# Expert stage of a decoder kernel: pairs of 128-row tiles, held expert numbers, three blocks of sequences

## The chip, the cores and the metric

The kernel runs on one core of one Trainium2 chip. The metric is device time of one execution in microseconds (us), and the median of several runs counts. Below, TensorE is PE in the rows, VectorE is DVE, ScalarE is ACT, GpSimd is POOL and SyncE is SP.

## What is computed

A decoder of two layers works on `x` of 32 sequences x 256 rows x 256 columns. The change touches the last layer's mixture of experts alone, with the routing ahead of it: for each of the 8192 rows a gate picks two of eight experts, each expert is two products with a bias and a relu between them, and the two results are added with the gate's scores.

```python
def _L1_ffn_ref(x, gate_w, gate_b, w1, b1, w2, b2):
    ...
    xf = x.reshape(b * t, d)
    scores = xf @ gate_w + gate_b
    topk_s, topk_i = jax.lax.top_k(scores, TOP_K)
    ...
    comb = jnp.zeros_like(scores).at[jnp.arange(n)[:, None], topk_i].add(topk_s)
    h = jnp.maximum(jnp.einsum('nd,edh->neh', xf, w1) + b1, 0.0)
    eo = jnp.einsum('neh,ehd->ned', h, w2) + b2
    out = jnp.einsum('ne,ned->nd', comb, eo)
    return out.reshape(b, t, d)
...
x = x + _L1_ffn_ref(_layernorm(x, axis=-1), L1_ffn_gate_w, L1_ffn_gate_b, L1_ffn_w1, L1_ffn_b1, L1_ffn_w2, L1_ffn_b2)
```

## The kernel before

Every stage is a program of its own for each engine, written out in order, with semaphores between the engines; nothing reorders it. The last two stages matter here.

**Routing pass** (`cross_pass`, to about 2397 us of the profile). It goes through the 32 sequences one after the other. For each it computes the gate on the normalized rows, and GpSimd scatters each row twice into the DRAM tensor `xs_d`, which has a region for each expert. The sequences are in two **blocks** of 22 and 10. Behind the last sequence of a block VectorE builds that block's tables (`tables`, lines 2062 to 2103): how many tiles each expert fills, and for each tile the expert's number (`ex.expert`) and the first row of the tile in `xs_d` (`ex.row`). SyncE then writes zeros behind each expert's rows (`pad`, eight transfers).

**Expert stage** (`experts_phase`, 2400 us to the end). A **tile** is 256 rows (`ex.TILE`), all of one expert: 51 tiles for the first block, 27 for the second. For tile m, in this order:

- SyncE loads the row number from the table (`value_load`, line 2273) and issues the transfer of the rows into `xs` (line 2276), five tiles ahead;
- TensorE transposes them (`xT`, result `d_T`), ScalarE and VectorE split the result into a high and a low part (`d_xh` line 2344, `d_xl` line 2374);
- `up`: TensorE loads the expert's number (line 2471) and runs 12 matmuls (line 2464, result `d_U`), three for each of two 128-row halves t and two chunks c, with weights addressed by that number;
- `add_b1`: VectorE loads the number (line 2379) and adds the bias (`d_up`, line 2383);
- `hT`: TensorE transposes that (`d_H`), ScalarE and VectorE make the relu in two parts (`d_hh` line 2350, `d_hl` line 2388);
- `down`: TensorE loads the number again, 12 matmuls (`d_O`); `add_b2`: VectorE loads the number again (line 2393), adds the bias (`d_eo`, line 2397), and SyncE stores the result in `eo_d`.

TensorE's order is hT(m), xT(m+2), up(m+1), down(m); VectorE's is h_low(m), x_low(m+2), add_b1(m+1), add_b2(m). A `value_load` shows in the trace as TENSOR_LOAD (the number into a register), FUSED_REGOPS and SEQ_ASSERT (the check of its range), on the queue of the engine that runs it (DVEq, PEldq, SPq).

**Merging.** When all tiles of a block are stored, GpSimd gathers the two results of each row, four indirect transfers for a sequence (`d_pick`, line 2331), and VectorE adds them with the gate's scores (`merge`: twice `d_x` line 2406, twice `d_y` line 2410); SyncE stores the result. The merges of the first block stand in VectorE's order behind tiles of the second (`ready_after`); those of the second block stand behind the last tile. The gathers run at most three sequences ahead of the merges.

Of the kernel before, what the change touches and what calls it, by code (L numbers as in the profile page):

```python
# [27 lines left out]
ALU = mybir.AluOpType  # L28
# [1066 lines left out]
class Dispatch:  # L1095

    def __init__(self, nc, ctx, B, S, NE, D):
        T = S // P
        sb = lambda name, shape, dt=F32: ctx.enter_context(nc.sbuf_tensor("e_" + name, shape, dt))  # L1100
        self.BLOCKS = (B - B // 3, B // 3)
        self.NE, self.TILE = NE, 2 * P
        most = max(self.BLOCKS) * S
        self.region = most + self.TILE
        self.stride = NE * self.region + (NE - 1) * self.TILE
# [586 lines left out]
def cross_pass(nc, a, x4_d, w, ex):  # L1692
# [6 lines left out]
    with ExitStack() as ctx:  # L1699
# [73 lines left out]
        def _(sync):  # L1773
# [18 lines left out]
            for k in range(NB_):  # L1792
                at, spare = ex.base[k] + NE * ex.region, (NE - 1) * ex.TILE
                sync.dma_start(ex.xs_d[at:at + spare, :].rearrange("(n p) d -> p n d", p=P),
                               zero[:, :].unsqueeze(1).broadcast_to([P, spare // P, D])).then_inc(dummies_zero, 16)
            def pad(k):
                sync.wait_ge(pads_ready, k + 1)
                for e in range(NE):
                    row = sync.value_load(pad_row[k][0:1, e:e + 1], min_val=0, max_val=ex.xs_d.shape[0] - ex.TILE)
                    sync.dma_start(ex.xs_d[bass.ds(row, ex.TILE), :].rearrange("(n p) d -> p n d", p=P),  # L1800
# [412 lines left out]
def experts_phase(nc, out, ex, D):  # L2213

    NE = ex.NE
    C, T = D // P, ex.TILE // P
    B = sum(ex.BLOCKS)
    ROWS = ex.xs_d.shape[0]
    TILES = [(k, j) for k, n in enumerate(ex.tiles) for j in range(n)]
    N = len(TILES)  # L2220
    XR, ER, GR = 6, 3, 3
    with ExitStack() as ctx:  # L2222
# [34 lines left out]
        first = [sum(ex.tiles[:k]) for k in range(len(ex.tiles))]  # L2257
# [12 lines left out]
        def _(sync):  # L2270
            def load(m):
                k, j = TILES[m]
                row = sync.value_load(ex.row[k][0:1, j:j + 1], min_val=0, max_val=ROWS - ex.TILE)
                if m >= XR:
                    sync.wait_ge(xT_psum, m - XR + 1)
                sync.dma_start(xs[m % XR][:, :, :], ex.xs_d[bass.ds(row, ex.TILE), :]
                               .rearrange("(t p) d -> p t d", p=P)).then_inc(xs_loaded[m % XR], 16)

            def store(m):
                k, j = TILES[m]  # L2280
                sync.wait_ge(eo_ready, m + 1)
                sync.dma_start(ex.eo_d[k][j * ex.TILE:(j + 1) * ex.TILE, :].rearrange("(t p) d -> p t d", p=P),
# [34 lines left out]
        def _(pool):  # L2317
# [3 lines left out]
            for k, n in enumerate(ex.BLOCKS):  # L2321
                done = first[k] + ex.tiles[k]
# [46 lines left out]
        def _(dve):  # L2369
# [6 lines left out]

            def add_b1(m):
# [13 lines left out]
            def add_b2(m):  # L2391
                k, j = TILES[m]
# [4 lines left out]
                v.tensor_tensor(eo[m % ER][:, :, :], halves(OB[m % 2]),  # L2397
                                b2[:, bass.ds(e, 1), :].broadcast_to([P, T, D]), ALU.add).then_inc(eo_ready, 1)
# [39 lines left out]
        def _(pe):  # L2438
# [9 lines left out]
            def xT(m):  # L2448
                pe.wait_ge(xs_loaded[m % XR], 16 * (m // XR + 1))
# [19 lines left out]
            def expert_of(m):  # L2469
                k, j = TILES[m]  # L2470
                return pe.value_load(ex.expert[k][0:1, j:j + 1], min_val=0, max_val=NE - 1)

            def up(m):
                e = expert_of(m)
# [3 lines left out]
                product(UB[m % 2], xh[m % 2], xl[m % 2], 0, e).then_inc(up_psum, 1)  # L2478

            def down(m):  # L2480
                e = expert_of(m)
# [3 lines left out]
                product(OB[m % 2], hh[m % 2], hl[m % 2], 1, e).then_inc(out_psum, 1)  # L2485

            pe.wait_ge(consts, 2)
            xT(0)
# [59 lines left out]
```

## Time and profile before

| what | us |
|---|---|
| median of 3 runs | 2826.81 |
| lowest and highest run | 2825.91 and 2835.41 |
| the profiled execution, its own time | 2832.51 |
| its span | 2830.8 |
| routing pass ends, expert stage begins | about 2400 |
| first result `d_eo` | 2440.65 |
| last result `d_eo` | 2767.59 |

The rows below are of the profiled execution; their times count from the start of its span. In a timeline the first number is the start, the second the duration, both in us, and in brackets stands how long the engine was idle ahead and who ended that.

### The profile page before, as it was taken

How to read it: one execution, taken by the hardware profiler on the slowest of the kernel's cores; microseconds unless marked ns; L12 is line 12 of the kernel's file. 1: busy time of each engine (PE TensorE's matmuls, PEld its weight loads, DVE VectorE, ACT ScalarE, POOL GpSimd, SP SyncE). 2: the span in 40 equal slices, each digit the busy share in tenths (PEclk: the TensorE clock that was granted, in tenths of full speed). 3: DMA queues.
4: the chain of work that ended last, by engine and by line, in shares of the span. 5: the costliest groups of instructions: out<-in, count | busy, mean ns of one | idle time of the engine just before them, and what ended most of it. 6: DMA issues, size and time to landing. Idle time of an engine off the chain costs nothing. (4 is left out here: it accounts for less than half of the span.)

```text
span 2830.8 us, 49241 instructions
## 1 busy us (share of the span) xinstructions
PE 2372.9 (84%) x16164; PEld 1860.8 (66%) x16164; DVE 1970.3 (70%) x4760; ACT 1441.5 (51%) x2778; POOL 1330.7 (47%) x1248
## 2 busy tenths in 40 slices
PE   5888888669999758999999999986999895699870
PEld 3666666459999635656656565655888784699770
DVE  4888888655656347888888888773777775567772
ACT  3666666345555336777777777763443341222220
POOL 5777777554443254534445354411666564000565
PEclk9999999879999978999999899998999998799995
DMA  2222221162212000100001000003333233544784
GB/s 70 60 73 63 65 71 53 49 165 67 93 55 70 21 22 19 35 27 31 27 31 35 27 31 27 23 23 101 105 101 105 94 126 113 166 140 139 243 283 152
DMA packets 208169, 226.68 MB, mean 80 GB/s; under 512 B 32255, under 2 KB 194049, under 8 KB 207665
## 3 DMA queue, kind: packets, MB, share of 16 engines
q1 hardware_dynamic: 186064, 175.05, 19.6%
q0 software_dynamic: 20480, 46.39, 5.2%
q8 instruction: 136, 2.23, 0.3%
q10 hardware_dynamic: 1376, 2.10, 0.2%
q14 instruction: 113, 0.92, 0.1%
HBM read 131.99 MB, written 95.49 MB: 80 GB/s over the span
## 5 line engine op out<-in xcount | busy, mean ns | idle before, releaser
L1326 POOL TENSOR_TENSOR f_hm<-f_hm,f_mhalf 128x64 f32<-128x64 f32 x32 | 347.4, 10855 | 2.7
L1506 DVE TENSOR_REDUCE f_nm<-f_raw 128x4 f32<-128x1024 f32 x256 | 311.8, 1218 | 33.1 <-PE f_raw L1627 32.8
L1399 ACT ACTIVATE f_PT<-f_sco 128x1024 f32<-128x1024 f32 x256 | 262.7, 1026 | 80.8 <-PE f_sco L1645 78.0
L2331 POOL DMA_INDIRECT d_pick<-expert_out,e_out_slots x128 | 130.9, 1023 | 292.2 <-DMA expert_out<-d_eo 234.7
L2350 ACT ACTIVATE d_hh<-d_H 128x512 fp32r<-128x512 f32 x78 | 46.6, 598 | 251.2 <-PE d_H L2444 251.2
L895 ACT ACTIVATE b_hT<-b_H,b_b1r 128x512 f32<-128x512 f32 x128 | 88.3, 690 | 163.4 <-PE b_H L1024 148.4
L1627 PE MATMUL f_raw<-f_k4T,f_q4T 64*128 64x256 f32 x1024 | 139.6, 353 | 37.4 <-DVE f_nm L1506 36.5
L1627 PEld LDWEIGHTS f_raw<-f_k4T,f_q4T 64*128 64x128 f32 x1024 | 83.7, 202 | 104.8 <-DVE f_nm L1506 54.0
L1864 POOL DMA_INDIRECT expert_in<-g_xm,e_slots x128 | 129.6, 1013 | 39.7 <-issue 37.0
L1039 PE MATMUL b_O<-b_w2l,b_hTh 128*128 128x256 f32 x512 | 145.8, 285 | 0.0
L1039 PE MATMUL b_O<-b_w2h,b_hTh 128*128 128x256 f32 x512 | 144.8, 283 | 0.0
L1039 PE MATMUL b_O<-b_w2h,b_hTl 128*128 128x256 f32 x512 | 143.6, 280 | 0.0
L849 POOL DMA_INDIRECT x_scratch<-b_y,b_idx x64 | 69.4, 1085 | 144.1 <-DVE b_y L972 128.2
L1645 PE MATMUL f_sco<-f_q4T,f_k4T 64*128 64x256 f32 x1024 | 124.2, 323 | 10.7 <-ACT f_PT L1399 7.4
L662 PE MATMUL a_bank<-a_w,a_xnT 128*128 128x512 f32 x256 | 127.4, 623 | 5.2 <-ACT a_xnT L392 3.4
L957 DVE TENSOR_TENSOR b_hTl<-b_hT,b_hTh 128x512 fp32r<-128x512 f32 x128 | 88.2, 690 | 61.7 <-ACT b_hTh L897 60.6
L1324 POOL TENSOR_SCALAR f_hm<-f_hm 128x64 f32<-128x64 f32 x32 | 16.8, 526 | 230.1 <-DVE f_hm L1470 230.1
L2464 PE MATMUL d_O<-d_w2l,d_hh 128*128 x312 | 91.5, 293 | 28.8 <-DVE d_hl L2388 28.8
L1317 POOL TENSOR_SCALAR f_rs<-f_mv 128x2 f32<-128x2 f32 x32 | 7.1, 220 | 231.1 <-DVE f_mv L1456 231.1
L2464 PE MATMUL d_U<-d_w1l,d_xh 128*128 x312 | 96.4, 309 | 18.4 <-DVE d_xl L2374 18.2
L1024 PE MATMUL b_H<-b_xTh,b_w1l 128*128 128x512 f32 x256 | 102.8, 402 | 2.5 <-DVE b_xTl L942 2.5
L1645 PEld LDWEIGHTS f_sco<-f_q4T,f_k4T 64*128 64x128 f32 x1024 | 85.7, 203 | 27.1 <-ACT f_PT L1399 12.5
(364 smaller groups left out, 7704.3 us busy)
## 6 DMA issues: line engine op xcount, KB each, us to landing
d_xs<-expert_in SPq DMA_DIRECT2D x78, 256.0 KB, 3.0
expert_out<-d_eo SPq DMA_DIRECT2D x78, 256.0 KB, 2.1
x_scratch<-a_x SPq DMA_DIRECT2D x64, 256.0 KB, 2.2
b_w<-in_L_ffn_W_dram SPq DMA_DIRECT2D x16, 1024.0 KB, 5.6
a_x<-in_x_dram SPq DMA_DIRECT2D x32, 256.0 KB, 3.7
a_cx<-in_ctx_dram SPq DMA_DIRECT2D x32, 256.0 KB, 3.1
f_x<-x_scratch SPq DMA_DIRECT2D x32, 256.0 KB, 2.7
f_xr<-x_scratch SPq DMA_DIRECT2D x32, 256.0 KB, 2.7
```

Source lines behind the costliest of these rows:

```text
L662: last = t_.matmul(bank_of(part)[:, :], xnT[b % 2][:, c, t * P:(t + 1) * P], w[:, c, 0:2 * D], start=c == 0, stop=c == C - 1)
L895: s.activation(hT[f % 4][:, :], HB[f % 4][:, :], ACT.Gelu, bias=b1r[:, e, f:f + 1], scale=RATIO).then_inc(hidden, 1)
L1024: last = t_.matmul(HB[f % 4][:, :], w[e % 2][:, c, cols], x[:, c, :], start=m == 0, stop=m == len(products) - 1)
L1039: last = t_.matmul(OB[t // 2][:, t % 2 * D:(t % 2 + 1) * D], h[:, f, cols], w[e % 2][:, f, :], start=f == 0 and m == 0, stop=f == FC - 1 a ...
L1326: g.tensor_tensor(hm[b % 2][:, :], hm[b % 2][:, :], mhalf[:, :], ALU.pow).then_inc(hroot, 1)
L1399: s.activation(PT[n % 3][:, t, :, :], heads(SCO), ACT.Exp, scale=float(DH) ** -0.5).then_inc(probs_ready, 1)
L1506: v.tensor_reduce(nm[:, t, g * HG:(g + 1) * HG], heads(RAW), AX.X, ALU.max, negate=True)\
L1627: last = t_.matmul(heads(RAW)[:, place(h), :], q4T[b % 3][at, h // 2, t * P:(t + 1) * P], k4T[b % 3][at, h // 2, :], start=True, stop=True)
L1645: last = t_.matmul(heads(SCO)[:, place(h), :], k4T[b % 3][at, h // 2, t * P:(t + 1) * P], q4T[b % 3][at, h // 2, :], start=True, stop=True)
L1864: g.indirect_dma_start(ex.xs_d, bass.IndirectOffsetOnAxis(ap=ex.slots[:, b, t, k:k + 1], axis=0), xm[b % 3][:, t, :], None, bounds_check=e ...
L2331: g.indirect_dma_start(pick[b % GR][:, t, c, :], None, ex.eo_d[k], bass.IndirectOffsetOnAxis(ap=ex.out_slots[:, b, t, c:c + 1], axis=0), b ...
L2464: last = t_.matmul(halves(bank)[:, t, :], x[:, c, t * P:(t + 1) * P], y_[:, bass.ds(e, 1), c, :].rearrange("p o d -> p (o d)"), start=c == ...
```

## The change

- **Tiles and pairs.** `ex.TILE` becomes 128 rows. The stage works on **pairs** of tiles that follow one another in the table (`PAIRS`); the two tiles of a pair may belong to two experts. A pair has the size of the former tile, and the buffers keep theirs. SyncE loads two row numbers and issues two transfers for a pair.
- **Expert numbers.** VectorE loads both numbers of a pair ahead of `add_b1` and keeps them for `add_b2`. `add_b1` and `add_b2` become two operations of 256 columns each, with a bias row each. TensorE keeps its numbers from `up` to `down`; it loads one of the next pair between the two halves of `up`, and one of the pair behind that between the halves of `down`.
- **Blocks.** Three of 16, 10 and 6 sequences in place of two of 22 and 10, so three tables and three rounds of pads. They have 72, 48 and 32 tiles, 36, 24 and 16 pairs. Merges stand behind every 1.5 pairs, from the fourth pair behind a block's last on; what is left then stands behind the last pair.

```diff
-        self.BLOCKS = (B - B // 3, B // 3)
-        self.NE, self.TILE = NE, 2 * P
+        self.BLOCKS = (B // 2, B // 2 - B // 5, B // 5)
+        self.NE, self.TILE, self.PAD = NE, P, 2 * P
...
-        self.tiles = [2 * n * S // self.TILE + NE - 1 for n in self.BLOCKS]
+        self.tiles = [2 * ((2 * n * S // self.TILE + NE) // 2) for n in self.BLOCKS]
...
-                if k + 1 < len(ex.BLOCKS):
-                    ready_after.append(first[k + 1] + 2 + b * (ex.tiles[k + 1] - 3) // n)
-                else:
-                    ready_after.append(N)
+                after = ready_after[-1] + 1.5 if ready_after else 0
+                ready_after.append(min(N, max(after, sum(pairs[:k + 1]) + 3)))
+        ready_after = [int(m) for m in ready_after]
...
             def load(m):
-                k, j = TILES[m]
-                row = sync.value_load(ex.row[k][0:1, j:j + 1], min_val=0, max_val=ROWS - ex.TILE)
+                k, j = PAIRS[m]
                 if m >= XR:
                     sync.wait_ge(xT_psum, m - XR + 1)
-                sync.dma_start(xs[m % XR][:, :, :], ex.xs_d[bass.ds(row, ex.TILE), :]
-                               .rearrange("(t p) d -> p t d", p=P)).then_inc(xs_loaded[m % XR], 16)
+                for t in range(T):
+                    row = sync.value_load(ex.row[k][0:1, j + t:j + t + 1], min_val=0, max_val=ROWS - ex.TILE)
+                    sync.dma_start(xs[m % XR][:, t, :], ex.xs_d[bass.ds(row, ex.TILE), :]).then_inc(xs_loaded[m % XR], 16)
...
             def add_b1(m):
-                k, j = TILES[m]
-                e = dve.value_load(ex.expert[k][0:1, j:j + 1], min_val=0, max_val=NE - 1)
+                es = held[m] = experts_of(m)
                 dve.wait_ge(up_psum, m + 1)
...
-                v.tensor_tensor(up_sb[m % 2][:, :, :], halves(UB[m % 2]),
-                                b1[:, bass.ds(e, 1), :].broadcast_to([P, T, D]), ALU.add).then_inc(up_ready, 1)
+                for t, e in enumerate(es):
+                    last = v.tensor_tensor(up_sb[m % 2][:, t, :], halves(UB[m % 2])[:, t, :],
+                                           b1[:, bass.ds(e, 1), :].rearrange("p o d -> p (o d)"), ALU.add)
+                last.then_inc(up_ready, 1)
...
             def add_b2(m):
-                k, j = TILES[m]
-                e = dve.value_load(ex.expert[k][0:1, j:j + 1], min_val=0, max_val=NE - 1)
+                es = held.pop(m)
...
-            def product(bank, high, low, n, e):
-                for t in range(T):
+            def product(bank, high, low, n, m, next_value):
+                for t in range(T):
+                    e = held[m, t]
+                    if t == 1:
+                        hold(*next_value)
                     for c in range(C):
...
             def up(m):
-                e = expert_of(m)
                 pe.wait_ge(xT_ready, m + 1)
...
-                product(UB[m % 2], xh[m % 2], xl[m % 2], 0, e).then_inc(up_psum, 1)
+                product(UB[m % 2], xh[m % 2], xl[m % 2], 0, m, (m + 1, 0)).then_inc(up_psum, 1)
...
             def down(m):
-                e = expert_of(m)
                 pe.wait_ge(hT_ready, m + 1)
...
-                product(OB[m % 2], hh[m % 2], hl[m % 2], 1, e).then_inc(out_psum, 1)
+                product(OB[m % 2], hh[m % 2], hl[m % 2], 1, m, (m + 2, 1)).then_inc(out_psum, 1)
```

VectorE, one round of the loop without a merge, before (ISA x2 behind a load is its check; the ISA or REGISTER_ALU ahead of an operation works out the address of the bias):

```order
L2374 TENSOR_TENSOR d_xl<-d_T,d_xh 128x512
L2379 TENSOR_LOAD e_expert
L2379 ISA x2
L2383 ISA
L2383 TENSOR_TENSOR d_up<-d_U,d_b 128x512
L2393 TENSOR_LOAD e_expert
L2393 ISA x2
L2397 ISA
L2397 TENSOR_TENSOR d_eo<-d_O,d_b 128x512
```

The same place now, up to the first half of `d_eo`; the other half follows:

```order
L2373 TENSOR_TENSOR d_xl<-d_T,d_xh 128x512
L2380 TENSOR_LOAD e_expert
L2380 ISA x2
L2380 TENSOR_LOAD e_expert
L2380 ISA x2
L2388 ISA
L2388 TENSOR_TENSOR d_up<-d_U,d_b 128x256
L2388 ISA
L2388 TENSOR_TENSOR d_up<-d_U,d_b 128x256
L2403 REGISTER_ALU
L2403 TENSOR_TENSOR d_eo<-d_O,d_b 128x256
```

The load that stood ahead of `d_eo` now stands ahead of `d_up`, behind the other one.

TensorE, the down product, from its load of the number on, before:

```order
L2471 TENSOR_LOAD e_expert
L2471 ISA x2
L2464 ISA
L2464 MATMUL d_O<-d_w2l,d_hh 128x256
L2464 REGISTER_ALU
L2464 MATMUL d_O<-d_w2h,d_hl 128x256
L2464 MATMUL d_O<-d_w2h,d_hh 128x256
L2464 ISA
L2464 MATMUL d_O<-d_w2l,d_hh 128x256
L2464 REGISTER_ALU
L2464 MATMUL d_O<-d_w2h,d_hl 128x256
L2464 MATMUL d_O<-d_w2h,d_hh 128x256
```

The down product now, from the second chunk of its first half on:

```order
L2481 REGISTER_ALU
L2481 MATMUL d_O<-d_w2l,d_hh 128x256
L2481 REGISTER_ALU
L2481 MATMUL d_O<-d_w2h,d_hl 128x256
L2481 MATMUL d_O<-d_w2h,d_hh 128x256
L2472 TENSOR_LOAD e_expert
L2472 ISA x2
L2481 REGISTER_ALU
L2481 MATMUL d_O<-d_w2l,d_hh 128x256
L2481 REGISTER_ALU
L2481 MATMUL d_O<-d_w2h,d_hl 128x256
L2481 MATMUL d_O<-d_w2h,d_hh 128x256
```

The load ahead of the product now stands behind the sixth of its twelve matmuls, and it brings a number for a later pair.

## Rows read from the trace of the kernel before

**Rows 1.** Busy time by stretch (start:end, length, busy per engine, granted TensorE clock, DMA share).

```profile
2450.00:2500.00 50.00, 50.00 (x423) 49.46 (x422) 35.17 (x53) 14.13 (x26) 0.00 (x0) 1.00 0.46 142
```

**Rows 2.** One line's instructions, 2397, from 2440 to 2630 us (duration ns min/median/max, starts).

```profile
L2397 DVE TENSOR_TENSOR d_eo<-d_O,d_b x50: 690/692/692, 2440.6 to 2627.0; 128x512 f32<-128x512 f32 x50
```

**Rows 3.** Timeline of VectorE, one round without a merge.

```profile
2502.40 0.69 DVE L2388 SCALAR_TENSOR_TENSOR d_hl<-d_H,d_hh 128x512 fp32r<-128x512 f32 x1 [0.27 <-ACT d_hh L2350]
2503.01 0.68 DVE L2374 TENSOR_TENSOR d_xl<-d_T,d_xh 128x512 fp32r<-128x512 f32 x1
2503.98 0.69 DVE L2383 TENSOR_TENSOR d_up<-d_U,d_b 128x512 f32<-128x512 f32 x1 [0.29 <-issue]
...
2506.14 0.69 DVE L2388 SCALAR_TENSOR_TENSOR d_hl<-d_H,d_hh 128x512 fp32r<-128x512 f32 x1 [0.27 <-ACT d_hh L2350]
```

**Rows 4.** Timeline of TensorE's weight loads, the first transposes behind that `d_up`.

```profile
2504.77 0.24 PEld L2444 LDWEIGHTS d_H<-d_ident,d_up 128*128 128x128 f32 x2
```

**Rows 5.** Loads of lines 2379 (2450 to 2630 us) and 2393 (2502 to 2505 us).

```profile
L2379 DVEq TENSOR_LOAD <-e_expert x48: 321/572/593, 2449.7 to 2628.4; - x48
...
L2393 DVEq TENSOR_LOAD <-e_expert x1: 301/301/301, 2504.0 to 2504.0; - x1
...
L2393 DVEq SEQ_ASSERT  x1: 23/23/23, 2504.6 to 2504.6; - x1
```

**Rows 6.** Timeline of VectorE, one round with a merge.

```profile
2715.43 0.69 DVE L2397 TENSOR_TENSOR d_eo<-d_O,d_b 128x512 f32<-128x512 f32 x1 [0.78 <-PE d_O L2464]
2716.04 0.87 DVE L2406 SCALAR_TENSOR_TENSOR d_x<-d_pick,e_coef,d_x 128x256 f32<-128x256 f32 x2
...
2717.62 0.68 DVE L2388 SCALAR_TENSOR_TENSOR d_hl<-d_H,d_hh 128x512 fp32r<-128x512 f32 x1
...
2720.28 0.69 DVE L2397 TENSOR_TENSOR d_eo<-d_O,d_b 128x512 f32<-128x512 f32 x1 [0.78 <-PE d_O L2464]
```

**Rows 7.** Timelines: first and last `d_eo`; first and last gather of the tail.

```profile
2440.65 0.69 DVE L2397 TENSOR_TENSOR d_eo<-d_O,d_b 128x512 f32<-128x512 f32 x1 [1.38 <-PE d_O L2464]
...
2767.59 0.69 DVE L2397 TENSOR_TENSOR d_eo<-d_O,d_b 128x512 f32<-128x512 f32 x1 [1.98 <-PE d_O L2464]
...
2771.35 1.00 POOL L2331 DMA_INDIRECT d_pick<-expert_out,e_out_slots  x1 [19.07 <-issue]
...
2823.22 0.99 POOL L2331 DMA_INDIRECT d_pick<-expert_out,e_out_slots  x1 [0.30 <-issue]
```

**Rows 8.** Timeline of VectorE in the attention stage: 256-column additions back to back.

```profile
1114.96 0.41 DVE L1491 TENSOR_TENSOR f_q<-f_qk,f_q 128x256 fp32r<-128x256 f32 x1
1115.30 0.42 DVE L1491 TENSOR_TENSOR f_k<-f_qk,f_k 128x256 fp32r<-128x256 f32 x1
```

**Rows 9.** The down product of rows 6: address operations; first and twelfth matmul.

```profile
L2464 PEldq FUSED_REGOPS  x2: 46/46/46, 2718.3 to 2718.6; - x2
...
2718.44 0.38 PE L2464 MATMUL d_O<-d_w2l,d_hh 128*128 x1 [0.86 <-DVE d_hl L2388]
...
2719.85 0.28 PE L2464 MATMUL d_O<-d_w2h,d_hh 128*128 x1
```

**Rows 10.** One load of the number on TensorE and its check.

```profile
L2471 PEldq TENSOR_LOAD <-e_expert x1: 299/299/299, 2501.1 to 2501.1; - x1
...
L2471 PEldq SEQ_ASSERT  x1: 18/18/18, 2501.6 to 2501.6; - x1
```

**Rows 11.** Timeline of SyncE in the routing pass: loads, a table between the last two.

```profile
2240.24 0.36 SPq L1777 DMA_DIRECT2D g_x<-x_scratch  x1
...
2253.15 0.36 SPq L1777 DMA_DIRECT2D g_x<-x_scratch  x1
...
2275.04 0.36 SPq L1777 DMA_DIRECT2D g_x<-x_scratch  x1
```

**Rows 12.** Timeline of SyncE at the end of the routing pass: the last pads.

```profile
2387.92 8.89 SPq L1800 DMA_DIRECT2D expert_in<-g_zero  x8
```

**Rows 13.** Timeline of SyncE at the start of the expert stage, ahead of the weights.

```profile
2400.89 1.59 SPq L2276 DMA_DIRECT2D d_xs<-expert_in  x2
```

More of the change, by code:

```diff
@@ L1100, in __init__ @@
         sb = lambda name, shape, dt=F32: ctx.enter_context(nc.sbuf_tensor("e_" + name, shape, dt))
-        self.BLOCKS = (B - B // 3, B // 3)
-        self.NE, self.TILE = NE, 2 * P
+        self.BLOCKS = (B // 2, B // 2 - B // 5, B // 5)
+        self.NE, self.TILE, self.PAD = NE, P, 2 * P
         most = max(self.BLOCKS) * S
-        self.region = most + self.TILE
-        self.stride = NE * self.region + (NE - 1) * self.TILE
-        self.tiles = [2 * n * S // self.TILE + NE - 1 for n in self.BLOCKS]
+        self.region = most + self.PAD
+        self.stride = NE * self.region + NE * self.TILE
+        self.tiles = [2 * ((2 * n * S // self.TILE + NE) // 2) for n in self.BLOCKS]
         self.base = [k * self.stride for k in range(len(self.BLOCKS))]
@@ L1792, in _ @@
             for k in range(NB_):
-                at, spare = ex.base[k] + NE * ex.region, (NE - 1) * ex.TILE
+                at, spare = ex.base[k] + NE * ex.region, NE * ex.TILE
                 sync.dma_start(ex.xs_d[at:at + spare, :].rearrange("(n p) d -> p n d", p=P),
@@ L1798, in pad @@
                 for e in range(NE):
-                    row = sync.value_load(pad_row[k][0:1, e:e + 1], min_val=0, max_val=ex.xs_d.shape[0] - ex.TILE)
-                    sync.dma_start(ex.xs_d[bass.ds(row, ex.TILE), :].rearrange("(n p) d -> p n d", p=P),
+                    row = sync.value_load(pad_row[k][0:1, e:e + 1], min_val=0, max_val=ex.xs_d.shape[0] - ex.PAD)
+                    sync.dma_start(ex.xs_d[bass.ds(row, ex.PAD), :].rearrange("(n p) d -> p n d", p=P),
                                    zero[:, :].unsqueeze(1).broadcast_to([P, T, D])).then_inc(pads_filed, 16)
@@ L2215, in experts_phase @@
     NE = ex.NE
-    C, T = D // P, ex.TILE // P
+    C, T = D // P, 2
     B = sum(ex.BLOCKS)
     ROWS = ex.xs_d.shape[0]
-    TILES = [(k, j) for k, n in enumerate(ex.tiles) for j in range(n)]
-    N = len(TILES)
+    PAIRS = [(k, j) for k, n in enumerate(ex.tiles) for j in range(0, n, T)]
+    N = len(PAIRS)
     XR, ER, GR = 6, 3, 3
@@ L2255, in experts_phase @@
         x5_rows, out_rows = rows(ex.x5_d), rows(out.rearrange("b s d -> (b s) d"))
-        first = [sum(ex.tiles[:k]) for k in range(len(ex.tiles))]
+        pairs = [n // T for n in ex.tiles]
         ready_after = []
@@ L2321, in _ @@
             for k, n in enumerate(ex.BLOCKS):
-                done = first[k] + ex.tiles[k]
+                done = sum(pairs[:k + 1])
                 for r in range(ER):
@@ L2375, in x_low, with experts_of @@
                     .then_inc(xT_ready, 1)
+            held = {}
+            def experts_of(m):
+                k, j = PAIRS[m]
+                return [dve.value_load(ex.expert[k][0:1, j + t:j + t + 1], min_val=0, max_val=NE - 1) for t in range(T)]
             def add_b1(m):
-                k, j = TILES[m]
-                e = dve.value_load(ex.expert[k][0:1, j:j + 1], min_val=0, max_val=NE - 1)
+                es = held[m] = experts_of(m)
                 dve.wait_ge(up_psum, m + 1)
@@ L2396, in add_b2 @@
                     dve.wait_ge(eo_stored[m % ER], 16 * (m // ER))
-                v.tensor_tensor(eo[m % ER][:, :, :], halves(OB[m % 2]),
-                                b2[:, bass.ds(e, 1), :].broadcast_to([P, T, D]), ALU.add).then_inc(eo_ready, 1)
+                for t, e in enumerate(es):
+                    last = v.tensor_tensor(eo[m % ER][:, t, :], halves(OB[m % 2])[:, t, :],
+                                           b2[:, bass.ds(e, 1), :].rearrange("p o d -> p (o d)"), ALU.add)
+                last.then_inc(eo_ready, 1)
             def merge(b):
@@ L2458, in hT, with hold @@
                 transposes(HB[m % 2], up_sb[m % 2]).then_inc(hT_psum, 1)
-            def product(bank, high, low, n, e):
+            held = {}
+            def hold(m, t):
+                if m < N:
+                    k, j = PAIRS[m]
+                    held[m, t] = pe.value_load(ex.expert[k][0:1, j + t:j + t + 1], min_val=0, max_val=NE - 1)
+            def product(bank, high, low, n, m, next_value):
                 for t in range(T):
+                    e = held[m, t]
+                    if t == 1:
+                        hold(*next_value)
                     for c in range(C):
@@ L2484, in down @@
                     pe.wait_ge(eo_ready, m - 1)
-                product(OB[m % 2], hh[m % 2], hl[m % 2], 1, e).then_inc(out_psum, 1)
+                product(OB[m % 2], hh[m % 2], hl[m % 2], 1, m, (m + 2, 1)).then_inc(out_psum, 1)
             pe.wait_ge(consts, 2)
+            for m, t in ((0, 0), (0, 1), (1, 1)):
+                hold(m, t)
             xT(0)
```

9 lines of the change are left out of this document (3 added, 6 removed).

## Prediction

> **What bounds the kernel now.** I read the profile page first, for where the edit lies, then busy time by stretch, and then the timelines of single engines, because the change touches only the routing pass and the expert stage behind it (2400 us to the end, 2830.8). Between 2450 and 2500 us TensorE is busy for all 50 us and its granted clock stays at 1.00 [rows 1]. That looks like a TensorE limit with nothing to spare beside it, and it is only half the story. A tile takes 3.80 us on average: 50 results `d_eo` start between 2440.6 and 2627.0, 186.4 / 49 [rows 2]. The timeline of VectorE shows why it isn't less [rows 3]. After `d_xl` at 2503.01 comes `d_up` at 2503.98, 0.97 later, with 0.29 idle that no other engine ends; `d_up` ends at 2504.67 and TensorE starts the transposes of `d_H` at 2504.77 [rows 4]. From `d_hl` to the next `d_hl` this loop through VectorE takes 3.74 us [rows 3]. So VectorE's chain and TensorE's queue are nearly equally long, and 0.1 us more on VectorE is 0.1 us more for the tile.
>
> The 0.97 is the load of the expert number. It is issued behind `d_xl`, and `d_up` can't be issued before its number is checked. Such a load takes 0.57 us in the median of the 48 steady tiles at line 2379 and 0.30 in the one at line 2393, which runs from 2504.0 to its check at 2504.6 [rows 5].
>
> While results are merged (22 of the last 27 tiles) the loop is another one: `d_eo` 2715.43, four merge operations from 2716.04, `d_hl` at 2717.62, then the twelve matmuls of the down product, next `d_eo` at 2720.28: 4.85 us [rows 6]. There the loads are hidden, since VectorE still has the merge to do when they are issued.
>
> The tail is GpSimd's alone: the last `d_eo` starts at 2767.59, the first of the last forty gathers at 2771.35, the last ends at 2824.21 [rows 7], and the span ends 6.6 later. That is 63.2 us behind the last product.
>
> **The change part by part.** The number of loads per step isn't halved by keeping them. Before, a tile had one expert, loaded twice on TensorE and twice on VectorE. Now a pair has two experts, each loaded once on each: two and two again. Only their places change, and the loads of rows on SyncE double.
>
> *Pairs instead of tiles.* 36 + 24 + 16 = 76 pairs replace 51 + 27 = 78 tiles, each with the same 32 TensorE operations. Counted from 0, pairs 0 to 38 are free of merges; 25 merges stand behind pairs 39 to 75 in the pattern two pairs with, one without; 7 are left for the tail.
>
> *VectorE without merge.* Both loads now stand ahead of `d_up`, one after the other. The second begins when the first is checked, and then `d_xl` has ended, as in the load at line 2393. Its whole chain comes on top: 0.63 us, from 0.6 in one-decimal starts plus the check [rows 5]. Nothing covers it: `d_hl` of the next pair needs `d_H`, which needs `d_up`. Bounds: 0, if it ran beside the first, and 0.90, if it took the 0.57 of line 2379. I take 0.63, as the row whose state is nearest. The halves of `d_up`: two operations of 256 columns start 0.34 apart and last 0.42 [rows 8], together 0.76 against 0.69, +0.07 (up to +0.13 if they start 0.40 apart, as the merge operations do [rows 6]). The loop becomes 3.74 + 0.63 + 0.07 = 4.44 us; TensorE needs 3.8 and so isn't the limit. The Trainium skill (Perfetto Trace Analysis, Optimizing Scalar/DVE Operations) gives about 125 ns of access overhead for each VectorE operation on PSUM. By it each split would cost 0.125 instead of 0.07, and the sum below would end 3 to 4 us higher; no two 256-column additions from PSUM stand back to back here, so no row decides.
>
> *TensorE, between the halves.* In the up product the new place is harmless: eight transposes and six matmuls, some 1.6 us, are queued ahead of it. In the down product it is not. With merges, `d_hl` ends at 2718.30, the down product's address operations run at 2718.3 and 2718.6, and its matmuls start from 2718.44, one per 0.128 us, the twelfth at 2719.85 [rows 9]. Before, the load stood ahead of the wait and cost nothing. Now it starts when six matmuls are issued, about 2718.8; load to check takes from 2501.1 to 2501.6, with the steps between some 0.65 [rows 10], and the address operation some 0.08: the seventh matmul is there at about 2719.6 instead of 2719.21. That is a stall of 0.40 us in the loop (bounds 0, if the load is issued during the wait, and 0.67, if it takes 0.57). With `d_eo` in two halves (+0.07) a pair with a merge takes 4.85 + 0.40 + 0.07 = 5.32. A pair without one, behind one with, has its loads hidden as the merge hides them: `d_hl` to the twelfth matmul 2.23 [rows 6, 9], to the next `d_H` 0.02, to the next `d_hl` 1.37 (2504.77 to 2506.14 [rows 3, 4]), with the stall 4.02. Without merges the stall lies in the 0.6 us that TensorE now idles, and costs nothing.
>
> *The sum from first to last `d_eo`.* Before: 2440.65 to 2767.59, 326.9 [rows 7]. After: 39 x 4.44 = 173.2; 24 x 5.32 = 127.7; 12 x 4.02 = 48.2; in all 349.1, **+22.2**.
>
> *Tail.* Gathers take 52.9 us for forty [rows 7], 1.32 each, 31.7 for the 24 of six sequences. 3.8 + 31.7 + 6.6 = 42.1 against 63.2: **-21.1**. Earlier gathers don't bind: a sequence takes 4 x 1.32 = 5.3 us, and 14.7 us pass per two merges.
>
> *Routing pass.* One more table is built. Where the only one in mid-pass was, the step from load to load grew from 12.91 to 21.89 us, by 8.98 [rows 11]. At 1.05 ns per column (0.69 less 0.42 over 256 [rows 3, 8]) the new middle one, with 256, 384 and 320 columns for 176, 408 and 704 in two, four and three operations, has 1088 columns fewer: 7.8. The first one has some 360 more: +0.4. The last one is covered by the eight pad transfers that SyncE issues to 2396.8 [rows 12]; nothing changes there. **+8.2** (7 to 9.5).
>
> *Start.* SyncE loads two more row numbers ahead of the weights, some 1.2 us each (1.59 for two issues with one load between them, less 0.4 for an issue [rows 13]): 2.4 later at most, 0 at least, as the bytes that the DMA engines have to move ahead of the first product are the same. I take **+0.5**, nearer to the bytes. In the loop SyncE's two loads take 2.4 of a pair's 4.4 to 5.3 us, and they lead by five pairs.
>
> In all +22.2 - 21.1 + 8.2 + 0.5 = **+9.8 us**. The profiled execution took 2832.51 (span 2830.8, 1.7 around it), 5.7 above the median of the runs, 2826.81; I add the difference to the median: 2837.
>
> **The rivals.** (1) *Long loads*, the one on the slower side: every added load takes the form seen at line 2379 (0.57, 48 loads [rows 5]), on VectorE and in TensorE's stall +0.27 on 39 and 36 pairs: +20.3, 2857. For it: that is the median at that very line. Against: 0.30 where nothing unstarted stood ahead of it [rows 5], and 0.30 on TensorE [rows 10]. It turns the result slower by over 0.5% from about 0.37 us per load.
> (2) *The second load is hidden* behind `d_xl`, by a VectorE that fetches ahead: 3.87 instead of 4.44, -22.2, 2814. Against: the load and its check run in order, and `d_up` starts only behind them [rows 3, 5].
> (3) *The stall between halves is hidden*: -14.4 on 36 pairs, 2822. The wait in the down product stands on an address operation, and in the trace that first ran when `d_hl` had ended [rows 9], so what is behind it waited too. The Trainium skill (Perfetto Trace Analysis, Tensor Engine Instruction) says that TensorE's instructions wait for semaphores in a queue of their own while the sequencer goes on; by that the load would run during the wait. That row speaks against it for this operation.
> (4) *Both hidden*: 2837 - 36.6 = 2800.
>
> **How the numbers follow.** Forecast 0.57 (2829 to 2845), long loads 0.15, (2) 0.10, (3) 0.12, (4) 0.06. 0.5%, about what a measurement can tell here, is 14 us: 2813 to 2841. Slower: all of (1) and a quarter of the forecast, 0.29. Faster: (4) and half of (2), 0.11. Same: 0.60. The range 2812 to 2852 holds the forecast, (2), (3) and the lower half of (1).
>
> **What would show it.** Right: `d_eo` 4.4 us apart up to pair 39 with about 0.9 idle ahead of `d_up`; then 5.3, 5.3, 4.0; a gap of 0.4 between the sixth and seventh matmul of a down product behind a merge; 24 gathers behind the last `d_eo`, 42 us to the end; two grown steps in the routing pass. Wrong: `d_eo` at 3.8 to 3.9 in the first block, or loads of 0.57 throughout.

## The result, and the profile after

The changed kernel is slower: 2858.96 us median (2849.92 to 2864.40, 9 runs) against 2831.04 (2825.91 to 2835.41, 10 runs) for the kernel before on the same chip, a ratio of 1.010 with a 95% interval of 1.0087 to 1.0114. The forecast was 2837, with a range up to 2852. Its difference was +9.8 us; the two profiled spans differ by 28.9 (2859.7 against 2830.8).

Where they lie, first the two ends. Below is the timeline of the changed kernel: the first and last `d_eo` (VectorE), then the first and last of the 24 gathers behind it (GpSimd).

```profile
2453.64 0.76 DVE L2403 TENSOR_TENSOR d_eo<-d_O,d_b 128x256 f32<-128x256 f32 x2 [0.68 <-PE d_O L2481]
...
2817.70 0.75 DVE L2403 TENSOR_TENSOR d_eo<-d_O,d_b 128x256 f32<-128x256 f32 x2 [1.93 <-PE d_O L2481]
...
2821.46 1.02 POOL L2330 DMA_INDIRECT d_pick<-expert_out,e_out_slots  x1 [9.81 <-DMA expert_out<-d_eo]
...
2852.26 1.00 POOL L2330 DMA_INDIRECT d_pick<-expert_out,e_out_slots  x1 [0.30 <-issue]
```

Against [rows 7]: the first `d_eo` is 13.0 later, first to last takes 364.1 us instead of 326.9 (+37.1), the tail 42.0 instead of 63.2 (-21.2). The tail came as forecast; the loop is 15 us worse than forecast, and what lies ahead of it 4 us.

The loop without merges is as forecast. A round on VectorE, beside [rows 3]:

```profile
2546.51 0.69 DVE L2394 SCALAR_TENSOR_TENSOR d_hl<-d_H,d_hh 128x512 fp32r<-128x512 f32 x1 [0.60 <-ACT d_hh L2349]
2547.12 0.68 DVE L2373 TENSOR_TENSOR d_xl<-d_T,d_xh 128x512 fp32r<-128x512 f32 x1
2548.72 0.76 DVE L2388 TENSOR_TENSOR d_up<-d_U,d_b 128x256 f32<-128x256 f32 x2 [0.92 <-issue]
```

From `d_xl` to `d_up` it is now 1.60 us, not 0.97, and 0.92 of it is idle that no engine ends: the 0.63 more that was forecast. (The median of 32 such rounds is 1.61; four of them take 1.96 or 1.97.) The two halves together take 0.76, as [rows 8] gave. (By the 125 ns of access overhead per PSUM operation that the Trainium skill states in Perfetto Trace Analysis, Optimizing Scalar/DVE Operations, the split would have cost 0.125; the trace shows 0.07.)

The stretch with merges is not. Here is TensorE in one down product behind a merge, then the load that stands between its halves:

```profile
2664.55 0.28 PE L2481 MATMUL d_O<-d_w2h,d_hl 128*128 x1
2664.67 0.28 PE L2481 MATMUL d_O<-d_w2h,d_hh 128*128 x1
2665.54 0.36 PE L2481 MATMUL d_O<-d_w2l,d_hh 128*128 x1 [0.60 <-issue]
...
2666.39 1.06 PE L2451 MATMUL d_H<-d_ident,d_up 128*128 128x128 f32 x4
2667.24 1.06 PE L2451 MATMUL d_T<-d_ident,d_xs 128*128 128x128 f32 x4
```

```profile
L2472 PEldq TENSOR_LOAD <-e_expert x1: 748/748/748, 2664.4 to 2664.4; - x1
L2472 PEldq FUSED_REGOPS  x1: 151/151/151, 2665.2 to 2665.2; - x1
L2472 PEldq SEQ_ASSERT  x1: 18/18/18, 2665.4 to 2665.4; - x1
```

The gap from the sixth to the seventh matmul is 0.87 instead of 0.12: this load took 0.75, not the 0.30 that I had used. And what follows is slow too. The windows of busy time (length, busy per engine, granted clock, DMA share) of the stretch ahead of this product, of the one behind it, and of the two kinds of rounds:

```profile
2660.00:2663.00 3.00, 3.00 (x26) 2.86 (x25) 2.10 (x6) 1.09 (x2) 2.39 (x3) 1.00 0.83 242
2666.40:2669.60 3.20, 3.20 (x17) 3.20 (x17) 2.08 (x4) 1.19 (x2) 2.00 (x2) 0.50 0.85 260
2470.00:2600.00 130.00, 124.47 (x950) 113.43 (x949) 82.73 (x180) 32.63 (x60) 0.00 (x0) 1.00 0.38 121
2640.00:2780.00 140.00, 113.87 (x820) 106.47 (x819) 97.74 (x226) 28.80 (x52) 68.34 (x69) 0.94 0.74 224
```

From 2666.40 to 2669.60 the granted clock is 0.50, that is 1.2 instead of 2.4 GHz: TensorE is busy all the time and runs 17 matmuls in 3.2 us; in the first window it ran 26 in 3.0. The pair behind has no merge and yet its products run in this slow stretch. The trace has six such stretches between the first merge and the last `d_eo`, some 3.4 us each, and what they cost can be read within this trace. Two pairs without a merge, each behind one with, from `d_eo` to `d_eo`, the first with a slow stretch in it, the second without:

```profile
2666.73:2671.95 5.22, 5.22 (x35) 5.22 (x34) 2.89 (x6) 1.19 (x2) 1.95 (x2) 0.72 0.83 247
2699.30:2703.49 4.19, 3.96 (x32) 3.60 (x31) 2.80 (x7) 1.09 (x2) 1.86 (x2) 1.00 0.87 253
```

Of the twelve pairs of this kind, the six that a slow stretch reaches take 5.07 us in the mean, the other six 4.15. The Trainium skill (TensorE: Matmul & The Clock Gate, A second HAM failure mode: psum-queue depth-cycling) tells of a kernel whose clock falls again and again because TensorE idles briefly between groups of matmuls; this trace agrees, with six falls, and none in the loop of e1 below, where the gap inside the product is gone.

Starts of `d_eo` give the mean step of each kind of pair. The table has them for all runs (medians of the timed runs; steps in us, from the profiled execution; "N" is a pair without a merge behind one with; "pass" runs from the first `g_x` of the routing pass to the first `d_eo`).

| run | median | ratio to before (95%) | pass | no merges | with merge | N | tail |
|---|---|---|---|---|---|---|---|
| before | 2831.0 | | 506.7 | 53 x 3.81 | 22 x 5.33 | 2 x 3.84 | 63.2 |
| after | 2859.0 | 1.0087 to 1.0114 | 518.4 | 39 x 4.38 | 24 x 5.75 | 12 x 4.61 | 42.0 |
| e1 | 2840.2 | 1.0018 to 1.0042 | 517.9 | 39 x 4.44 | 24 x 4.92 | 12 x 4.13 | 41.7 |
| e2 | 2848.7 | 1.0051 to 1.0076 | 518.4 | 39 x 4.04 | 24 x 5.64 | 12 x 4.51 | 41.6 |
| e3 | 2819.6 | 0.9947 to 0.9974 | 517.0 | 39 x 3.88 | 24 x 4.87 | 12 x 4.42 | 41.8 |
| e4 | 2843.2 | 1.0026 to 1.0052 | 511.7 | 45 x 3.82 | 26 x 4.85 | 13 x 3.74 | 41.8 |
| x2 | 2838.3 | 1.0003 to 1.0028 | 520.1 | 39 x 4.38 | 24 x 5.57 | 12 x 4.10 | 24.3 |
| x3 | 2828.7 | one run | 517.3 | 39 x 4.38 | 24 x 5.56 | 12 x 4.14 | 19.2 |
| x4 | 2864.7 | 1.0098 to 1.0140 | 517.7 | 39 x 4.40 | 24 x 5.87 | 12 x 4.49 | 41.5 |
| x5 | 2848.5 | 1.0048 to 1.0082 | 518.1 | 39 x 4.35 | 24 x 5.46 | 12 x 4.08 | 41.7 |
| e7 | 2832.2 | 0.9990 to 1.0014 | 517.2 | 39 x 4.12 | 24 x 4.90 | 12 x 4.53 | 41.7 |
| e9 | 2838.3 | 1.0016 to 1.0038 | 517.2 | 39 x 4.33 | 24 x 4.94 | 12 x 4.61 | 42.0 |
| e10 | 2819.0 | 0.9942 to 0.9970 | 519.9 | 39 x 3.89 | 24 x 4.87 | 12 x 4.37 | 41.8 |
| e5 | 2854.7 | 1.0059 to 1.0094 | 513.3 | 50 x 4.32 | 21 x 5.76 | | 63.0 |
| e8 | 2838.4 | 1.0002 to 1.0026 | 513.5 | 50 x 4.12 | 21 x 5.59 | | 63.4 |
| e6 | 2821.6 | 0.9953 to 0.9977 | 511.7 | 50 x 3.89 | 21 x 5.60 | | 63.0 |

### The profile page after: what moved, and what is told of

Its sections match the earlier page's. It is cut to its first block and busy times, and to the rows that moved or that the text cites. A ratio compares the mean times of both kernels' runs of the same rounds, so it can differ in the third digit from the quotient of the medians.

```text
span 2859.7 us, 50469 instructions
## 1 busy us (share of the span) xinstructions
PE 2398.8 (84%) x16100; PEld 1867.0 (65%) x16100; DVE 1980.0 (69%) x4925; ACT 1440.0 (50%) x2774; POOL 1329.6 (46%) x1249
```

## The experiments

**Are the loads the loss, and which?** e1 puts TensorE's loads back ahead of the waits, e2 puts VectorE's behind `d_up`, e3 does both.

```diff
 def product(...):                       # e1, e3
-        if t == 1:
-            hold(*next_value)
 def up(m):
+    hold(m + 1, 0)
 def down(m):
+    hold(m + 2, 1)
 def add_b1(m):                          # e2, e3
-    es = held[m] = experts_of(m)
+    es = held[m]
 def add_b2(m):
     es = held.pop(m)
+    if m + 2 < N:
+        held[m + 2] = experts_of(m + 2)
     dve.wait_ge(out_psum, m + 1)
```

> TensorE's two loads of a pair stand ahead of the waits of the up and the down product again, still for a later pair and still kept; all else is the changed kernel. Theory (the stall between the halves): in the stretch with merges the load between the sixth and the seventh matmul of a down product took 0.60 us in the median (0.34 to 1.06) instead of the 0.30 of all other loads, the gap was 0.72 (matmul to matmul), TensorE idled and its granted clock fell, so that the pair behind it ran slower too. Then the gap goes, a pair with a merge takes 4.9 us instead of 5.75, one without 3.6 instead of 4.6: 24 x 0.83 + 12 x 1.0 = 32 us less, 2827. Rival (the rest of the excess comes from the doubled row loads and transfers of SyncE beside the gathers): only the 0.40 us per pair of the prediction goes, 14 us, 2845.

> VectorE's two loads stand behind d_up, ahead of the wait for the down product, and bring the numbers of the pair after the next; all else is the changed kernel. Theory (both loads ahead of d_up are the loop of the stretch without merges): a pair there goes from 4.38 us to the 3.80 that TensorE needs, 39 x 0.58 = 22.6 us less, 2836; the stretch with merges stays as it is. Rival (TensorE's own stall between the halves, or the two additions in place of one, hold the loop too): 4.1 to 4.2 us per pair, 7 to 11 us less, 2850.

> Both moves together: TensorE's loads ahead of the waits, VectorE's behind d_up. Theory: the two costs lie in different stretches and add up, 32 + 22.6 = 54.5 us less, 2804, and faster than the kernel before by 0.9%: loop 39 x 3.80 + 24 x 4.92 + 12 x 3.62 = 310 us from first to last d_eo. Rival (a common next limit: VectorE's chain with merges now carries two loads behind d_up and ahead of d_eo): a pair with a merge stays above 5.3 us, and the gain is 40 us at most, 2819.

e1 is 18.7 us faster than the changed kernel. The granted clock of the stretch with merges is back:

```profile
2640.00:2780.00 140.00, 122.52 (x960) 114.27 (x959) 112.69 (x260) 32.61 (x60) 81.55 (x80) 1.00 0.87 264
```

A pair with a merge takes 4.92, exactly the 4.85 + 0.07 of the prediction without its stall, with the same SyncE loads and the same gathers, so the rival of e1 falls, though its 2845 is nearer to the median than the theory's 2827. For the theory asked for 32 us, and the loop of the profiled execution is 23.5 shorter: N is 4.13, not 3.6, and the first stretch lost 2.4.

What holds N at 4.13 can be seen beside e4, which is the kernel before with three blocks (below). Both have the load of the number ahead of the down product; in N that product need not wait for `d_hl`, so nothing hides the load. The last matmul of the up product and the first of the down product, in e1 and then in e4:

```profile
2725.61 0.28 PE L2479 MATMUL d_U<-d_w1h,d_xh 128*128 x1
2725.99 0.36 PE L2479 MATMUL d_O<-d_w2l,d_hh 128*128 x1
```

```profile
2683.76 0.28 PE L2464 MATMUL d_U<-d_w1h,d_xh 128*128 x1
2683.88 0.28 PE L2464 MATMUL d_O<-d_w2l,d_hh 128*128 x1
```

e2 brings 10.3 us, not 22.6, and its rival came close: without VectorE's chain ahead of it, TensorE's stall between the halves comes to light, and a pair takes 4.04. With both moved it is 3.88. So the two costs hide each other in the first stretch (19 us less with both moves, 11 for the two moves added up), and e3 gains 39.4 by the medians, against 29.0 for e1 and e2 together (by the loops of the profiled executions 42.6 against 40.6). It is less than the 54.5 expected: N stays at 4.42. There VectorE's two loads, now behind `d_up`, hold `d_eo`. The last matmul of a down product, the checks of the two loads, and `d_eo`:

```profile
2658.87 0.28 PE L2482 MATMUL d_O<-d_w2h,d_hh 128*128 x1
```

```profile
L2380 DVEq SEQ_ASSERT  x2: 23/23/23, 2658.7 to 2659.3; - x2
```

```profile
2659.54 0.76 DVE L2405 TENSOR_TENSOR d_eo<-d_O,d_b 128x256 f32<-128x256 f32 x2 [1.18 <-PE d_O L2482]
```

The row names the down product, but that ended at 2659.15; the second check started at 2659.3. In eight of the twelve pairs `d_eo` starts 0.20 us behind that check, 0.22 to 0.86 behind the down product's end; in e1 it is 0.13 behind that end in the median. In the mean of the twelve it is 0.39 in e3 and 0.18 in e1, which makes 0.21 of the 0.29 between 4.42 and 4.13. With that wait aside, VectorE in e3 shows the one ahead of `d_up` gone; `d_up` follows `d_xl` at once:

```profile
2502.72 0.68 DVE L2373 TENSOR_TENSOR d_xl<-d_T,d_xh 128x512 fp32r<-128x512 f32 x1
2503.45 0.76 DVE L2388 TENSOR_TENSOR d_up<-d_U,d_b 128x256 f32<-128x256 f32 x2
```

e3 is faster than the kernel before by 0.4%, 0.996 (0.9947 to 0.9974).

**Why is the load in the down product long?** It takes 0.30 without merges, and up to 1.06 with. x2 takes GpSimd's gathers away and loads as many bytes by SyncE; x3 loads these bytes for the first three sequences alone. Both sum up other numbers.

```diff
 def load_x5(b):                         # x2; in x3 only if b < GR
     sync.dma_start(x5[b % GR][:, :, :], x5_rows[b]).then_inc(x5_loaded[b % GR], 16)
+    sync.dma_start(pick[b % GR][:, :, :, :], ...rows of ex.x5_d...).then_inc(picked[b % GR], 16)
 def _(pool):
-    ...g.indirect_dma_start(pick[b % GR][:, t, c, :], ...)
```

> The changed kernel without GpSimd's gathers of the expert stage: SyncE loads as many bytes per sequence (256 KB, of other rows, so the sums are of other numbers) into the same buffers in one plain transfer; merges as before. It asks what makes a load between the halves of a down product last 0.60 us beside merges and 0.30 without. Theory (GpSimd's issuing of gathers beside it): the loads fall to 0.30, the gap between the sixth and seventh matmul from 0.72 to 0.42, and a pair with a merge takes 5.3 us instead of 5.75. Rival (the bytes that the transfers move, or the loads of SyncE and VectorE at the same moment): the loads stay near 0.6 and a pair with a merge near 5.7. The tail says nothing here, since it is the gathers'.

> As x2_plain_loads, but only the first three sequences' buffers are loaded at all, and later merges use the same numbers again: neither gathers nor their 512 KB per sequence move beside the merges (x2's expectation gave 256 KB, which was half of it). Theory (the bytes that DMA moves lengthen the load between the halves): it falls to 0.30, and a pair with a merge takes 5.3 us. Rival (it is the state of TensorE, which waited for d_hl just before, and not the traffic): the load stays at 0.58 to 0.60 and a pair with a merge at 5.57, as in x2.

The load stays long in both, so both theories fall. In x3 one took 592 ns with no gather and no such bytes beside it:

```profile
L2460 PEldq TENSOR_LOAD <-e_expert x1: 592/592/592, 2659.6 to 2659.6; - x1
```

```profile
2659.88 0.28 PE L2469 MATMUL d_O<-d_w2h,d_hh 128*128 x1
2660.60 0.35 PE L2469 MATMUL d_O<-d_w2l,d_hh 128*128 x1 [0.44 <-issue]
```

So the common 0.6 is not the gathers'. But the loads above it are gone (the longest is 0.61 in both), and the clock hardly falls any more (1.00 and 0.99 from 2640 to 2780, where the changed kernel has 0.94). These two runs therefore price the stall by itself: 5.57 a pair with a merge, 0.65 above e1, and N at 4.10 to 4.14. What the changed kernel has on top is 0.18 and 0.5. The 0.5 of N is the clock's: its own six pairs at full clock take 4.15. The 0.18 is mixed: the 18 pairs with a merge that no slow stretch reaches take 5.62, the other six 6.14, but in those six the load was long too, 0.75 to 1.06.

x4 and x5 move that load behind the third and the ninth matmul.

```diff
 def product(...):
-        if t == 1:
-            hold(*next_value)
         for c in range(C):
+            if 2 * t + c == (1 if n else 2):      # x5: (3 if n else 2)
+                hold(*next_value)
```

> The changed kernel with the load in the down product behind the third of its twelve matmuls instead of the sixth, some 0.36 us earlier; the one in the up product stays behind the sixth. In all traces so far a TensorE load was long (0.59 in the median) in 85 of 88 cases in which an addition d_up started within 0.3 us behind it and TensorE had waited just before, and 0.30 where only one of the two held. Theory (a start of d_up beside it makes the load long): it now ends before d_up starts, 0.30; gap behind the third matmul 0.45, a pair with a merge 5.3 us instead of 5.75, 11 us less, 2848. Rival (TensorE's wait just before it makes it long): the load stays at 0.59 and the gap at 0.7, and being nearer to the wait, the granted clock falls as before: 2859.

> The changed kernel with the load in the down product behind the ninth matmul, some 0.36 us later than behind the sixth, so that the second addition d_up starts beside it instead of the first. Theory (the start of any of the two additions d_up makes it long): 0.59 and a gap of 0.7 behind the ninth matmul, 5.75 us per pair with a merge, 2859. Rival (only the first addition's start, or the nearness of TensorE's wait): 0.30, gap 0.42, 5.3 us, 2848.

These don't settle the question that they were for: in x4 `d_up` still began within the load (0.25 behind its start in a round at 2662.8), which took 0.63 in the median; in x5 it took 0.48, anything from 0.30 to 1.09. What makes a load twice as long there stays open. They show something more useful: the largest gap in a down product with merges is 0.89 behind the third matmul, 0.72 behind the sixth and 0.46 behind the ninth (medians), and the kernel takes 2864.7, 2859.0 and 2848.5. Behind a wait the sequencer is hardly ahead of its engine, and gets ahead slowly. x5 has the gathers and, at 0.99, nearly the full clock, and its N is 4.08, which fits a 4.61 that is the clock's.

**Can the loads be hidden better?** All three move TensorE's loads within e3.

```diff
 hT(m)                                   # e7, e9, e10
+hold(m + 2, 0)
 xT(m + 2)
 def up(m):
-    hold(m + 1, 0)
+    hold(m + 1, 1)                      # e9; in e7 between the halves, in e10 not here
 def down(m):
-    hold(m + 2, 1)                      # e7, e9; stays in e10
```

> As e3_both_moved, but TensorE's two loads stand elsewhere: one between the transposes of d_up and those of d_xs, one between the halves of the up product, none in or ahead of the down product. In e3 the load ahead of the down product held it back in the pairs without a merge behind one with (4.42 us a pair). Theory (eight operations queued ahead cover each load): those 12 pairs take 3.9 us, the 39 first ones 3.8 instead of 3.88, 9 us less than e3, 2811. Rival (VectorE's loads behind d_up hold those pairs, or two loads in a row of twenty operations are as bad as before): as e3, 2819.

> As e3_both_moved, with TensorE's two loads of a pair each behind four transposes: one between those of d_up and those of d_xs, one between those of d_xs and the up product; none in a product or ahead of the down product. Theory (TensorE is ahead of its queue behind transposes and not within products: in e3 and e7 the gap was 0.02 to 0.03 us at these two places, 0.05 ahead of the down product and 0.27 between halves): 39 x 3.82 + 24 x 4.88 + 12 x 4.0 = 314 us against 321 in e3, 2812. Rival (the pairs without a merge are held by VectorE's loads behind d_up): 12 x 4.4, 2817 to 2819.

> As e3_both_moved, with TensorE's two loads of a pair sixteen of its 32 operations apart: one between the transposes of d_up and those of d_xs, one ahead of the down product. Theory (a load takes away what the sequencer is ahead, and some twelve operations or more must pass until the next: e3 had 12 and 20 between them and lost 0.05 per pair without merges, e7 10 and 22 and lost 0.3, e9 4 and 28 and lost 0.5): 3.80 to 3.84 per pair without merges, 2815 to 2818. Rival (the place counts, not the distance, and the one between the transposes costs 0.03 to 0.05 itself): 3.9 or more, 2820 or more.

e7 and e9 are worse, and my reasons for them fell. N did not come down either (4.53 and 4.61, at the full clock), as their rivals had it: VectorE's loads behind `d_up`, which hold `d_eo` in e3, stand there in all three. In e7 the load between the halves of the up product opens a gap of 0.32 there instead of 0.12. In e9 a gap of 0.52 opens ahead of every up product, in the stretch without merges:

```profile
2501.14 0.63 PE L2454 MATMUL d_T<-d_ident,d_xs 128*128 128x128 f32 x4
2502.01 0.38 PE L2482 MATMUL d_U<-d_w1l,d_xh 128*128 x1 [0.24 <-issue]
```

The two loads stand only four operations apart:

```profile
L2475 PEldq TENSOR_LOAD <-e_expert x2: 297/298/298, 2500.4 to 2501.2; - x2
L2475 PEldq FUSED_REGOPS  x2: 151/151/151, 2500.7 to 2501.5; - x2
L2475 PEldq SEQ_ASSERT  x2: 18/18/18, 2501.0 to 2501.7; - x2
```

The first starts at 2500.4, when six of the matmuls ahead of it have yet to start; the second at 2501.2, when three have. So the first load used up the lead, and the second stood bare. The Trainium skill (Advanced Engine Details and Errata, Engine Queue Depths) gives TensorE a queue of 64; by it both loads would have been covered; in this round the sequencer was six matmuls ahead. e10, with sixteen operations between the loads, is no better than e3 (3.89 against 3.88): its theory fell and its rival came near (3.9 or more, 2820 or more, measured 2819.0); twelve were enough already.

**The blocks.** e4 is the kernel before with only the three blocks and the new rule for merges; e5 is the changed kernel with the two old blocks and the old rule; e8 and e6 are e7 and e3 with them.

```diff
-self.BLOCKS = (B - B // 3, B // 3)                    # e4; the other way round in e5, e6, e8
+self.BLOCKS = (B // 2, B // 2 - B // 5, B // 5)
```

> The kernel before (tiles of 256 rows of one expert, loads as before) with only the blocks of 16, 10 and 6 sequences and the changed rule for the merges. 39 + 27 + 19 = 85 tiles: 42 x 3.80 + 26 x 4.85 + 17 x 3.62 = 347 us against 326.9, +20; tail -21. Theory (the third block sets the routing pass's growth of 13 us): +12, in all 2831 + 20 - 21 + 12 = 2842. Rival (the growth comes from tiles of 128 rows, by wider tables and more spare rows): routing +4, in all 2834.

> The changed kernel with the two blocks of 22 and 10 sequences and the rule for the merges of the kernel before: 48 + 24 = 72 pairs of 128-row tiles, all loads as in the changed kernel. It asks what the third block is worth by itself. Theory (the pairs without merge run at 4.38 us, with merge at 5.75, whatever the blocks are): 50 x 4.38 + 21 x 5.75 = 340 us from first to last d_eo against 364, tail 63 instead of 42, routing pass about 6 less: 2850. Rival (the merges stand closer together here and GpSimd's gathers, 5.3 us per sequence, fall behind): 21 pairs at 6.2 us, 2860.

> As e7_pe_loads_spread, with the two blocks of 22 and 10 sequences and the rule for the merges of the kernel before. Theory: 50 x 3.82 + 21 x 5.3 (the gathers' pace, 4 x 1.32) = 302 us from first to last d_eo, tail 63, routing pass 6 less than with three blocks: 2814, so that the third block is worth nothing. Rival (merges at 4.9 us, not held by the gathers): 2805.

> As e3_both_moved, with the two blocks of 22 and 10 sequences and the rule for the merges of the kernel before. It asks whether the three blocks pay once the loads are out of the way. Theory (the tail gives 21 us for three blocks, the gathers' pace holds the pairs with merges at 5.6 in two): 50 x 3.88 + 21 x 5.59 = 311 us from first to last d_eo against 321, tail +21.6, routing pass -4.9: 2826, the third block worth 6 us. Rival (without the gathers' hold, 4.9 us): 297 us, 2812.

The pass of e4 is 5.0 us longer than before, that of e5 6.5, and the changed kernel has 11.6 (the kernels with its blocks and tiles spread from 517.0 to 520.1). The steps from load to load in which a table is built, less the usual 12.9, tell more. The one before costs 9.0; e4's two cost 7.8 and 7.1, 5.9 more; e5's one, for 96 tiles instead of 51, costs 11.9, 3.0 more; the changed kernel's two together 9.5 more. So the growth is neither the third block's nor the smaller tiles' alone, and e4's rival (+4) was nearer than its theory (+12). e4 lost 19.7 us in the loop (346.6), as expected, against 21.4 in the tail. These parts are of its profiled execution, which took 2834.7; by the medians it is slower by 0.39% (0.26 to 0.52), and what its median has above 2834.7, 8.5 us, no trace shows. e5 is 4.3 us faster than the changed kernel by the medians, but its interval (1.0059 to 1.0094) overlaps that one's; e6 and e3 overlap too. The third block is worth about nothing in the changed kernel and in e3. e5's steps came as its theory had them. With two blocks the pairs with merges go at 5.6 us in e6, as expected, and in e8, above the 5.3 expected there. e8 missed its 2814 by 24 us: 21 x 0.29 = 6 are these, 50 x 0.30 = 15 are e7's misplaced loads.

## Why the prediction was wrong

**Right:** the tail (42.0 against 42.1) and the chain of both loads ahead of `d_up` (1.61 from `d_xl` to `d_up` against 0.97 + 0.63, a pair 4.38 against 4.44, so rival 2 falls; the first stretch came out 2.5 us shorter than forecast). There is a stall between the halves (rival 3 falls): by the rule of the Trainium skill (Perfetto Trace Analysis, Tensor Engine Instruction) the load would have run during the wait; it ran at 2664.4, behind the first matmuls, so the trace speaks against it here.

**Wrong: the stall in the down product**, "a stall of 0.40 us in the loop". Its load was taken from [rows 10], where TensorE was deep in work. At its new place it took 0.60 in the median, and at full clock the pair lost 0.65 (x2, x3): 24 x 0.25 = 6.0 us more than forecast. The bound named for it, 0.67, was right, but I gave the chance to the near row. The trace of the kernel before had a nearer one. With merges, six of its 46 TensorE loads took 0.55 to 0.89, among them the one that ran during the very product of [rows 9]:

```profile
L2471 PEldq TENSOR_LOAD <-e_expert x1: 586/586/586, 2719.7 to 2719.7; - x1
```

Rival 1 ended near the measured time (2857), by half its mechanism: the long loads are TensorE's in this one place, and VectorE's chain had none on top.

**Wrong: left out that TensorE, made to wait and then to stand again, loses its clock.** The working had the clock at 1.00 throughout. Six of the stalled products were followed by some 3.4 us at 0.50. Beside x2 the changed kernel has (5.75 - 5.57) x 24 + (4.61 - 4.10) x 12 = 10.4 us on top. Of the 6.1 in N, the pairs of its own trace put 6 x (5.07 - 4.15) = 5.5 down to the clock. The 4.3 of the pairs with a merge are in part loads above 0.6, another side of the first mistake: four pairs at full clock whose load took 0.73 to 0.95 needed 5.88. By these, an estimate, 6 x (6.14 - 5.88) = 1.6 are the clock's and 2.7 the longer loads'.

**Wrong: the pair without a merge behind one with**, "to the next `d_hl` 1.37 ..., with the stall 4.02", so 3.62 without it. That followed VectorE's chain alone and fell below the 3.74 of e4, where TensorE runs such a pair without a gap. It also took TensorE's work as unchanged, "the same 32 TensorE operations", and put the doubled address operations at nothing. At full clock N is 4.10 to 4.15 with the stall (x2, x3, the changed kernel's own six) and 4.13 in e1, where the load opens a gap ahead of the product instead: +0.1 x 12 against the forecast, 1.2 us. That it came so near is luck, since its 3.62 was too low.

These are 17.6 us less the 2.5 above, 15.1 of the loop's 15.0.

**Too small: the routing pass**, "+8.2". In the changed kernel the two tables in mid-pass cost 22.10 - 12.9 = 9.2 (below, beside [rows 11]) and 22.2 - 12.9 = 9.3 for the one at 2178.8, against 9.0 for the one before: 9.5 more for both. The one at 2178.8 came as forecast. The middle one should have cost 7.8. Its own operations did get shorter by what the columns gave (8.14 us from first to last, 9.43 for the table before), but the step between the loads did not. In four kernels with the same pass (e3, x3, e7, e9) the two steps are 10.3 and 8.1 to 8.2, the same sum; why it divides so is open.

```profile
2317.27 0.36 SPq L1777 DMA_DIRECT2D g_x<-x_scratch  x1
...
2339.37 0.36 SPq L1777 DMA_DIRECT2D g_x<-x_scratch  x1
```

Another 2.1 us lie between the pass's first `g_x` and its ninth (43.7 against 41.6). They are not shown to be the change's: those four kernels have 41.6 to 41.7 there, the other seven with this pass 43.3 to 43.7. With 1.4 us of the pass's later start (1935.27 against 1933.91; among the kernels here, with the same code ahead of it, that start spreads from 1932.2 to 1939.9) that is the 13.0. The start of the stage, forecast at +0.5, added 0.1 (93.95 us from the last `g_x` to the first `d_eo` against 93.85).

## What to carry over

A register load is cheap only where its engine's sequencer is ahead by more than the load, its check and the address behind it take, some 0.65 us here. Ask at each new place how many operations are queued ahead then: none behind a wait, few inside a product, and few close behind another load. Take the price of the load from the stretch where it will stand. Where an engine is made to idle, ask too what its clock does to the work that follows, and hold each chain against the time that every engine on it needs by itself.

## What was not expected of the hardware

- The same load of one number on TensorE took 0.30 us nearly everywhere in the changed kernel and 0.60 in the median, up to 1.06, inside a product that had just waited. Neither gathers nor their bytes nor the place of VectorE's loads make the common 0.6 (x2, x3, and e2 with VectorE's loads elsewhere: 0.597). It is not bound to the inside of a product either: in e1, with the loads ahead of the waits, 24 of 78 in the stretch without merges took 0.45 or more. Its cause is open.
- In the round of e9 shown, TensorE's sequencer was six matmuls ahead in steady work, and a second load four operations later opened a gap of 0.52 us.
- The granted clock went to 0.50 for at least 3.2 us, while TensorE was busy all the time, after a gap of 0.87 us behind an earlier wait of 0.90. In e1 the waits of 0.90 stayed, the gaps went, and the clock was 1.00 throughout the loop.
